# Two cross-attention layers: value projections ahead of a split-bound key, a normalisation in three parts, output projections in halves

**Profiler page.** One profiled execution on the slowest core, in us unless ns is written; L12 is line 12 of the kernel. 1 busy time (PEld: TensorE's weight loads), 2 busy tenths in 40 slices (PEclk: granted clock), 3 DMA queues, 4 the chain that ended last, 5 costly groups with the idle time before them and its releaser, 6 DMA issues.

```text
span 1614.6 us, 42314 instructions
## 1 busy us (share of the span) xinstructions
PE 1531.3 (95%) x17920; PEld 1157.8 (72%) x17920; DVE 905.5 (56%) x2276; ACT 587.3 (36%) x1194; POOL 680.8 (42%) x662
## 2 busy tenths in 40 slices
PE   6998899998999989998999989999899998999797
PEld 4776677776787667776778767776677776776665
DVE  4355335686267743677256762567535774466463
ACT  3233223442344323443234432444234442344133
POOL 1143134562356423564245622455225642346354
PEclk9998799999999999999999999999999999999699
DMA  8754231345214660355513553144601563022210
GB/s 301 280 186 140 103 135 59 111 155 204 91 59 147 213 224 8 116 159 174 201 52 115 170 171 143 60 138 159 212 7 60 169 206 139 19 80 72 86 46 24
DMA packets 117289, 209.64 MB, mean 130 GB/s; under 512 B 9725, under 2 KB 90493, under 8 KB 116509
## 3 DMA queue, kind: packets, MB, share of 16 engines
q1 hardware_dynamic: 116988, 206.60, 37.6%
q10 hardware_dynamic: 112, 0.34, 0.1%
HBM read 153.96 MB, written 76.57 MB: 143 GB/s over the span
## 4 chain that ended last, share of the span: by engine, by line
PE 85%; DVE 8%; DMA 3%; issue 2%; POOL 1%; ACT 0%; POOLq 0%; SPq 0%; ACTq 0%; DVEq 0%
PE sc_ps L740 21%; PE job_ps L663 17%; PE job_ps L676 16%; PE pv_ps L761 11%; PE max_ps L700 10%; PE job_ps L776 4%; PE job_ps L787 4%; DVE max_ps L974 3%; DVE xt_lo L961 2%; PE job_ps L804 2%; DVE norm L1076 1%; DMA max_keys<-mask_rows 1%; POOL rstd L1189 1%; DMA weights<-in_Wk0T_dram 1%; DMA weights<-in_Wv0T_dram 1%
## 5 line engine op out<-in xcount | busy, mean ns | idle before, releaser
L974 DVE CUSTOM_DVE_ANT_0 max_ps<-max_ps,bias_row 112x500 f32<-112x500 f32 x768 | 506.9, 701 | 366.0 <-PE max_ps L700 365.4
L930 ACT ACTIVATE probs<-sc_ps 125x448 f32<-125x448 f32 x768 | 381.2, 543 | 441.5 <-PE sc_ps L740 413.0
L1178 POOL TENSOR_TENSOR acc<-acc,probs 125x448 f32<-125x448 f32 x384 | 443.3, 1180 | 130.1 <-ACT probs L930 130.1
L1178 POOL TENSOR_TENSOR acc<-probs 125x448 f32<-125x448 f32 x128 | 146.8, 1169 | 429.4 <-ACT probs L930 429.4
L740 PE MATMUL sc_ps<-max_rows,max_keys 64*125 64x224 f32 x1536 | 235.2, 273 | 2.6 <-DVE max_rows L986 1.4
L761 PE MATMUL pv_ps<-probs,vals 125*32 125x112 f32 x6144 | 230.2, 268 | 0.5 <-ACT probs L930 0.5
L663 PE MATMUL job_ps<-xt_hi,wk_hi 128*128 128x500 f32 x384 | 166.8, 434 | 31.2 <-DVE xt_lo L961 31.2
L740 PEld LDWEIGHTS sc_ps<-max_rows,max_keys 64*125 64x125 f32 x1536 | 179.5, 189 | 8.6 <-DMA max_keys<-mask_rows 3.4
L870 ACT ACTIVATE key_hi<-job_ps,cols 128x500 fp32r<-128x500 f32 x96 | 65.3, 680 | 292.8 <-PE job_ps L663 211.7
L761 PEld LDWEIGHTS pv_ps<-probs,vals 125*32 125x32 f32 x6144 | 136.1, 110 | 45.3 <-issue 1.4
L676 PE MATMUL job_ps<-wv_hi,xt_hi 128*125 128x512 f32 x384 | 160.7, 418 | 3.5 <-DVE xt_lo L1050 1.3
(11 more groups left out here) (92 smaller groups left out, 2455.8 us busy)
## 6 DMA issues: line engine op xcount, KB each, us to landing
vals<-in_ctx_dram SPq DMA_DIRECT2D x32, 750.0 KB
context_turned<-in_ctxT_dram SPq DMA_DIRECT2D x7, 3000.0 KB, 18.4
mem_hi<-context_hi SPq DMA_DIRECT2D x28, 750.0 KB, 6.0
xt_lo<-context_turned SPq DMA_DIRECT2D x21, 1000.0 KB, 5.2
context_hi<-xt_hi SPq DMA_DIRECT2D x21, 1000.0 KB, 4.2
context_lo<-xt_lo SPq DMA_DIRECT2D x21, 1000.0 KB, 7.3
mem_lo<-context_lo SPq DMA_DIRECT2D x27, 750.0 KB, 4.5
wo<-in_Wo0T_dram SPq DMA_DIRECT2D x8, 1024.0 KB, 7.0
```

The costliest lines, as they stand in the source:

```text
L930: nc.scalar.activation(tile_of(n).rearrange("p j c -> p (j c)"), sc_ps[n % SC][0:TP, 0:W], ACT.Exp).then_inc(s_exp, 1)
L974: nc.vector.tensor_tensor_reduce(out=bank, in0=bank, in1=bias_row[:, layer, c * CW:(c + 1) * CW], scale=1.0, scalar=FLOOR, op0=ALU.add, op ...
L1178: nc.gpsimd.tensor_tensor(acc[0:TP, h, :], first, probs[0:TP, n % RING * W:(n % RING + 1) * W], ALU.add).then_inc(s_acc, 1)
```

**Starting point.**

- Time, median of 3: 1618.05 us (1613.28 to 1620.53)
- Profiled execution: 1616.43 us, span 1614.6 us
- TensorE busy: 1531.3 us (95%), granted clock 0.963
- VectorE / ScalarE / GpSimd busy: 905.5 / 587.3 / 680.8 us
- Chain that ended last: TensorE 85%, VectorE 8%, DMA 3%, issue 2%, GpSimd 1%
- Copy of one context within the device memory (DMA issues): 3000 KB, 18.4 us from issue to landing

**Task.**

```python
def layer0(x, ctx, mask):
    Q, K, V = x @ Wq.T + bq, ctx @ Wk.T + bk, ctx @ Wv.T + bv      # 32 heads of 16
    attn = softmax(where(mask, Q K^T / 4, -inf))
    x = x + (attn V) @ Wo.T + bo
    return layernorm(x) * ln_g + ln_b
def layer1(x, ctx, mask):
    z = layernorm(x) * gamma + beta
    attn = softmax(where(mask, (z @ Wq1.T) ctx^T / 4, -inf))
    return x + (attn ctx) @ Wout.T
```

**Modification.** The order of tokens is changed in the first units, in the slots (1, 3, b) and (0, 0, d) of every turn, and in the last units. "ln" becomes three tokens with the same instructions. An output projection of 56 x 512 becomes two of 56 x 256 at the columns 0 and 64 of the array, and its sum with the residual becomes two. On SyncE the copy of context 1 moves ahead of the load of the key weights, that of context 2 behind the loads of context 1, and the load of the queries of batch 1 ahead of both.

```diff
--- before.py
+++ after.py
@@ -59,6 +59,7 @@
 PT = T // PARTS
 TAIL = 1
 ROUNDS = NC * PR
+HALF = P // 2
 TU = RG * G
 
 
@@ -73,6 +74,7 @@
 
 
 
+LN = ("centre", "scale", "normalise")
 OPEN = ["spread", "R", "max", "sum"]
 START = [V(j, 0) for j in range(6)] + [K(0, 0), K(1, 0), K(2, 0)] + [x for j in range(6, J) for x in (V(j, 0), "R")] + [K(3, 0)]
 
@@ -90,13 +92,12 @@
 
     return [((0, 0, 0), plain(("spread", K(4, 0), "R"), g1=(K(5, 0), "R"), g5=("R", K(6, 0)))),
             ((0, 1, 0), plain(g1=("R", K(7, 0)), g3=("R", K(8, 0)))),
-            ((0, 2, 0), plain(("spread", "max", K(9, 0), "sum", "R"), g1=(K(10, 0), "R"), g3=("R", K(11, 0)), g4=("R", "split", "split"),
-                              g5=("R", "split", "split", "q0"))),
-            ((0, 3, 0), plain(("spread", "max", "sum", K(0, 1), "split"), g1=("R", "split", V(0, 1), "split"), g2=("R", "split", K(1, 1), V(1, 1)),
-                              g3=("R", "split", V(2, 1), "split"), g4=("R", "split", "split", K(2, 1)), g5=("R", V(3, 1), "R"))),
-            ((0, 0, 1), [["max", "sum", V(4, 1)], group(V(5, 1), ("out", 0, 0)), group(V(6, 1), "ln", V(7, 1)),
-                         group("z", V(8, 1), "Q1"), group("spread", V(9, 1), "R", V(10, 1), "R"),
-                         group("R", V(11, 1), "R", K(3, 1), "R", "R")])]
+            ((0, 2, 0), plain(("spread", "max", K(9, 0), "sum", "R"), g1=(K(10, 0), "R"), g3=("R", K(11, 0)), g4=("R", "split", "split", "q0"),
+                              g5=("R", "split", "split"))),
+            ((0, 3, 0), plain(("spread", "max", "sum", "split", "split", K(0, 1)), g1=("split", "split", "R", V(0, 1)),
+                              g2=("split", "split", "R", K(1, 1), V(1, 1)), g3=("split", "split", "R", V(2, 1)), g4=("R", K(2, 1)), g5=("R", V(3, 1), "R"))),
+            ((0, 0, 1), [["max", "sum", V(4, 1)], group(V(5, 1), ("out", 0, 0), *LN), group(V(6, 1), V(7, 1), "z"),
+                         group("Q1", "spread", V(8, 1), "R", V(9, 1), "R"), group("R", V(10, 1), "R"), group("R", K(3, 1), "R", V(11, 1))])]
 
 
 def turn_of(b):
@@ -108,9 +109,9 @@
             ((0, 2, c), plain(g5=("R", K(11, c)))),
             ((1, 2, b), plain(g2=("R", "split"), g4=("R", "split"), g5=("R", ("out", 1, b - 1)) if b else ("R",))),
             ((0, 3, c), plain(g1=("R", "split"), g2=("R", "split", "q0"), g3=("R", "split"), g4=(V(0, d), "R", "split"), g5=("R", K(0, d)))),
-            ((1, 3, b), plain(OPEN + ["split"], g1=(V(1, d), "R", "split", ("out", 0, c)), g2=(K(1, d), "ln", V(2, d), "R", "split", "split"),
-                              g3=("z", "R", "split", "split"), g4=(K(2, d), "Q1", "R"), g5=("R", V(3, d)))),
-            ((0, 0, d), plain(OPEN + [V(4, d)], g1=(V(5, d), "R"), g2=(V(6, d), "R", V(7, d)), g3=(V(8, d), "R"),
+            ((1, 3, b), plain(OPEN + ["split"], g1=(V(1, d), "R", "split", ("out", 0, c)), g2=(K(1, d), *LN, V(2, d), "R", "split", "split"),
+                              g3=("z", V(3, d), "split", "split", "R"), g4=(K(2, d), "Q1", "R"), g5=("R", V(4, d)))),
+            ((0, 0, d), plain(g1=(V(5, d), "R"), g2=(V(6, d), "R", V(7, d)), g3=(V(8, d), "R"),
                               g4=(V(9, d), "R", V(10, d)), g5=("R", V(11, d), K(3, d))))]
 
 
@@ -118,8 +119,8 @@
 
     c = b + 1
     rest = [((0, 3, c), plain(g5=("R", ("out", 1, b - 1)))),
-            ((1, 2, b), plain(g2=("R", ("out", 0, c)), g3=("ln", "R"), g4=("z", "R"))),
-            ((1, 3, b), [["max", "Q1", "sum", "spread"], group("R"), group("R"), group("R"), group("R"), group("R", "R")]),
+            ((1, 2, b), plain(g2=("R", ("out", 0, c)), g3=(LN[0], "R", LN[1]), g4=("R", LN[2]), g5=("z", "R", "Q1"))),
+            ((1, 3, b), plain()),
             ((1, 0, c), plain(g5=("R", ("out", 1, b)))), ((1, 1, c), plain()), ((1, 2, c), plain()),
             ((1, 3, c), [["max", "sum"]] + [group()] * (G - 1))]
     head = turn_of(b)[:4]
@@ -414,6 +415,7 @@
                     sp.wait_ge(s_wcopy, 16)
                     sp.dma_start(wv_lo[:, :, :].bitcast(F32), by_rows(w_dram[0])).then_inc(s_wv, 16)
                     sp.dma_start(w_dram[1], Wk0T).then_inc(s_wcopy, 16)
+            sp.dma_start(ctx_dram[1], ctxT[1]).then_inc(s_ctx, 16)
             sp.wait_ge(s_wcopy, 32)
             sp.dma_start(wk_lo[:, :, :].bitcast(F32), by_rows(w_dram[1])).then_inc(s_wk, 16)
 
@@ -511,8 +513,6 @@
                 sp.wait_ge(s_split_lo, (k + 1) * PARTS)
                 sp.dma_start(hi_dram[0, k * P:(k + 1) * P, :], xt_hi[:, k, :].bitcast(F32)).then_inc(s_kept, 16)
                 sp.dma_start(lo_dram[0, k * P:(k + 1) * P, :], xt_lo[:, k, :].bitcast(F32)).then_inc(s_kept, 16)
-            copy_ctx(1)
-            copy_ctx(2)
             load_bias(1, 0)
             sp.wait_ge(s_xout, 16)
             load_x(0)
@@ -522,10 +522,11 @@
             load_mem_hi(0, 0)
             load_mem_lo(0, 0)
             load_mem_hi(1, 0)
-            sp.wait_ge(s_ctx, 32)
+            load_q0(1)
+            sp.wait_ge(s_ctx, 16)
             for c in range(NC):
                 load_xt(1, c)
-            load_q0(1)
+            copy_ctx(2)
             behind_maxima(AT[0, 3, 0])
             load_bias(0, 1)
             keep(1, 0)
@@ -784,7 +785,9 @@
                 pe.wait_ge(s_free_dve, banks.freed(("sum", AT[layer, UL - 1, b])))
                 pe.wait_ge(s_wo, 16 * (min(WO_FOR.index(key) if key in WO_FOR else len(WO_FOR), len(WO_FOR) - 1) + 1))
                 for n in range(KT):
-                    mm = pe.matmul(bank[0:S, :], attn_of(layer, b)[:, n, :], wo[:, n, :], start=n == 0, stop=n == KT - 1)
+                    for p in range(2):
+                        mm = pe.matmul(bank[p * HALF:p * HALF + S, 0:H // 2], attn_of(layer, b)[:, n, :], wo[:, n, p * H // 2:(p + 1) * H // 2],
+                                       start=n == 0, stop=n == KT - 1, skip_group_check=True, tile_position=(0, p * HALF))
                 mm.then_inc(s_job, 1)
 
             def to_layer1(b):
@@ -820,6 +823,8 @@
                         to_layer1(banks.batch(u))
                     elif x == "Q1":
                         queries1(banks.batch(u))
+                    elif isinstance(x, str):
+                        continue
                     elif x[0] == "K":
                         project_key(x)
                     elif x[0] == "V":
@@ -1060,18 +1065,24 @@
             set_rows(0)
             dve.wait_ge(s_rows, 32)
 
-            def normalise(b, step):
+            def centre(b, step):
 
                 dve.wait_ge(s_free_dve, banks.freed(("out", 0, b)))
                 moments(0, resid[0:S, :], step)
                 step.inc(nc.vector.scalar_tensor_tensor(out=resid[0:S, :], in0=resid[0:S, :], scalar=mv[:, 0, 0:1], in1=g_row[:, :],
                                                         op0=ALU.subtract, op1=ALU.mult))
+
+            def rescale(b, step):
+
                 step.wait()
                 dve.wait_ge(s_rstd, 2 * b + 1)
                 step.inc(nc.vector.scalar_tensor_tensor(out=resid[0:S, :], in0=resid[0:S, :], scalar=rstd[:, 0, :], in1=b_row[:, :],
                                                         op0=ALU.mult, op1=ALU.add))
                 step.wait()
                 moments(1, resid[0:S, :], step)
+
+            def normalise(b):
+
                 dve.wait_ge(s_rstd, 2 * b + 2)
                 nc.vector.tensor_scalar(norm[:, :], resid[0:S, :], mv[:, 1, 0:1], rstd[:, 1, :], ALU.subtract, ALU.mult).then_inc(s_norm, 1)
 
@@ -1092,12 +1103,18 @@
                 nc.vector.scalar_tensor_tensor(out=q_lo[1][:, :, :], in0=bank, scalar=SCALE, in1=q_hi[1][:, :, :].bitcast(F32),
                                                op0=ALU.mult, op1=ALU.subtract).then_inc(s_free_dve, 1)
 
-            def projected(key):
+            def projected(key, step):
 
                 _, layer, b = key
                 dve.wait_ge(s_x1 if layer else s_x, 16 * (b + 1))
                 dve.wait_ge(s_job, banks.done(key))
-                nc.vector.tensor_tensor(resid[0:S, :], job_ps[banks.slot(key)][0:S, :], resid[0:S, :], ALU.add).then_inc(s_free_dve, 1)
+                for p in range(2):
+                    c = slice(p * H // 2, (p + 1) * H // 2)
+                    add = nc.vector.tensor_tensor(resid[0:S, c], job_ps[banks.slot(key)][p * HALF:p * HALF + S, 0:H // 2], resid[0:S, c], ALU.add)
+                    if p == 0:
+                        step.inc(add)
+                        step.wait()
+                add.then_inc(s_free_dve, 1)
 
             step = Steps(dve, s_dve)
             pieces = 0
@@ -1121,8 +1138,12 @@
                             pieces += 1
                         elif x == "q0":
                             queries0(UNITS[u][2] + 1)
-                        elif x == "ln":
-                            normalise(b, step)
+                        elif x == "centre":
+                            centre(b, step)
+                        elif x == "scale":
+                            rescale(b, step)
```

(12 more changed lines are left out.)

**Forecast.** TensorE, busy for 95% of the span and carrying 85% of the chain, was taken to bound the kernel. Terms 26 + 14 + 26 + 6 + 5 - 10 = 67 us less gave about 1551 us, range 1530 to 1582.

**Effect.** Change in run time: -4.4%.

The kernel after takes 1544.97 us (median of 4, 1541.45 to 1546.18), the kernel before 1616.63 us beside it (median of 4). The ratio is 0.9564, 95% interval 0.9549 to 0.9578: about 70 us less.

What follows compares the result with a forecast made beforehand.

Steps and rivals of the forecast that it cites:

- The waits for the splits: Steady turns, third key projection of the next batch: about 26 of 31.2 us waiting goes, plus 14 us of slow projection.
- The output projections in halves: Each output projection, 3.59 us, falls to an estimated 2.0 as two column groups overlap; 1.6 saved sixteen times, 26 us.
- The strongest rival: VectorE truly limits the steady stretch, so waits reappear at neighbouring rounds; with its other parts about 1630 us; slower: chance 0.03.
- Its other two parts: Halves do not overlap and issue limits them, 8 us more; the early copy costs its full 18 us.
- The normalisation in the last units: Last turn: normalisation spread over rounds, so 6 of the 6.9 us wait for it go.
- The earlier query load and query split of batch 1: Batch 1's query load and query split come earlier, freeing some 5 us.
- The early copy of context 1: Start: copy ahead of the key weights delays their load and draining of the first value projections; 10 us charged.

**Why the prediction was right, and where it was wrong.**

The forecast was 1551 us, 67 us less; measured were 1544.97 and about 70 us less. The main cause is that, of the 10.2 us gained in each of the last three steady turns, 6.8 come from keeping TensorE supplied ahead of the key projection that waits for its splits (4.2 us less idle time, 2.0 us less for this projection at twice the clock, some 0.5 us elsewhere), and 3.4 from output projections at twice the pace. With the halves undone the kernel took 1571.7 us; with the two value projections of a turn in their old slots it took 1570.0; both against 1545.

**The waits for the splits, forecast at 26 us of idle time and 14 us of slow projections, 40 together.** Right. In the kernel before, the third key projection of each turn waited 4.3 us for VectorE's last split and then took 5.03 us in the mean of the six; the slowest took 5.25 at a granted clock of 0.53, which is 1.2 GHz for nearly all of it, where its neighbours took 2.93. In the kernel after the sum of the waits is 4.2 us instead of 31.2, 27.0 less, and the projection takes 2.99 us at a clock of 1.00, 2.4 GHz: six times 2.0 is 12 us. Together that is 39 us. Of the 27.0 us, 5.7 lay in the first units, where the new order takes the splits earlier, and not in the turns. Two moves share the gain of a turn. The value projection ahead of the wait is worth 4.0 to 5.3 us in the last three turns: without it the wait came back at 2.4 us and the projection took 4.5 us in four turns and 5.37 in two. The round of maxima behind the splits is worth some 1.4 us a turn when the value projection is there (1551.9 us with it ahead of the value projection and the splits), as VectorE then reaches the splits sooner. The two don't add up to 6.8 exactly, as each shortens the same wait: with the old slots of the value projections and the new place of the maxima, 2.8 us a turn of it were left (191.25 us before, 185.05, and 3.4 for the halves). The Trainium skill says in "TensorE: Matmul & The Clock Gate", Part 1, "What's actually happening", that the slow state is the default and that activity releases it. The trace agrees: 0.56 us of work in 4.8 us stood before the fall to 0.53, and the clock held where work was put there. Busy time alone did not always bring it back: in the last units, with their old order, TensorE was busy for all of 16 us, 7.0 of them with the 32 small products of the queries, at a clock of 0.51.

**The output projections in halves, forecast at 1.6 us each and 26 us together.** Right, a little low. One took 3.59 us in 8 instructions and now takes 1.87 in 16. With the halves alone the old kernel took 1588.3 us, 25.5 less; with the halves undone the new one took 29 more. Sixteen times 1.72 is 27.5. So the saving is TensorE's own time and depends little on the order. The Trainium skill says in "TensorEngine Tiling (Array Packing)", "When to Use Tiling", that a stationary operand of 64 columns or less allows two column tiles. The trace agrees with two side by side: 56 columns here, and 1.87 is 0.52 of 3.59.

**The strongest rival, that VectorE limits the stretch and the waits come back nearby.** It did not happen. The halves alone left the wait for the splits at 27.4 us, less than before, and in the kernel after no wait near the place grew beyond 0.7 us. Its other two parts did not come either: the halves overlap, and the early copy cost 8.6 us and not 18.

**The normalisation in the last units, forecast as 6 of 6.9 us of wait.** This step failed in its reading. The sum of these waits fell only to 6.2 us, since one of 3.0 us is left in the last units and one of 3.2 us arose in the first units, at 215 us, where the second layer's queries are now wanted right behind. There they took 7.01 us against 3.51 before, at half the clock. Still the last units gained 9.1 us by their order (183.6 us against 192.7 with the old order), more than the wait itself: behind the shorter gap less work runs at half the clock. In the old order it was 23 us at a clock of 0.50 to 0.51; in the new one the clock is at 0.99 from 1462 to 1472 us, and the normalisation had ended 17 us before that stretch. I had counted the wait and not what it does to the clock, which I had counted elsewhere.

**The earlier query load and query split of batch 1, forecast at 5 us.** This step failed: the stretch gained what was forecast, but for the most part by something else. From the end of unit 3 to that of unit 5 the kernel before took 104.4 us, the kernel after 96.2, which is 8.2 us less, 1.7 of them from one output projection in halves. The first of the two units won 10.9 us. Two waits for splits, 2.5 and 3.1 us, are gone, as the splits now stand ahead of the rounds of maxima, and the three key projections take 10.5 us instead of 14.0, since two of them no longer run at half the clock. That is 9.1 of the 10.9 us, and some 1.8 are left for the earlier queries. The forecast had read its 5 us from a row in which GpSimd, and not TensorE, stands still for 4.91 us; TensorE waited 1.6 us for what followed, and that wait is gone. The second unit lost 2.8 us net, at the new wait for the normalisation. The query load was not moved by itself in any run, so its share stays an estimate from these rows.

**The early copy of context 1, forecast at 10 us of loss.** Right: with the copy alone put back it took 1536.4 us, 8.6 us less. The copy delays the load of the key weights (14.81 us on the chain, 8.54 before), ScalarE can't read the value projections until it has made the high part of those weights, and TensorE waits 5.5 us for it. That wait too is paid twice. In the kernel after the granted clock is 0.83 from 32 to 52 us, and the first 48 value products take 12.90 us against 11.44. Nothing later in the kernel wanted the copy earlier: with the copy put back no time was lost again behind the start.

The forecast added up to 67 us. Measured one by one the steps are 25.5 to 29 us for the halves, 39 for the splits and the projections behind them, 9 for the last units and -8.6 for the copy, 65 to 69 us in all. The 1 to 5 us that are left of the 70 lie in the first units and in small differences, and were not separated. So the sum came out this near in part by luck: the last units gave 3 us more than forecast, and the query load some 3 less.

**What to carry to other kernels.**

Where an engine with a clock that follows its activity waits for a few microseconds, price the wait with the work right behind it: here 4.3 us of wait cost 6.0 to 6.5, and behind a wait of 7 us the next 23 us ran at half speed. Independent work that is due soon anyway is the cheapest filler, and it belongs directly ahead of the wait; the helper engine's own order (splits ahead of maxima) is worth a look as well. A product with few stationary columns (56 here) can be cut along its streamed side and run as two side by side, and a bulk copy that nobody awaits should not be put ahead of a load that opens the kernel.

**What the runs showed of the hardware.**

- Two matrix products of 56 columns at the columns 0 and 64 of the array overlapped nearly fully: 16 instructions of 256 columns took 1.87 us where 8 of 512 took 3.59.
- Behind a wait of 2.4 us the next 5.4 us were granted a clock of 0.50, while waits of 0.7 us left it at 1.00. Of the same wait in six turns, two had the projection behind it at 5.37 us and four at 4.5. Behind waits of 1.8 us for the maxima both are seen in the kernel after: 0.50 to 0.52 for the next 3 us at 189, 1472 and 1503 us, and 1.00 at 1521 us.
- The queries of the second layer, 32 products, took 3.51 us at the full clock and 7.01 at 0.50.
- A copy of 3 MB within the device memory, issued ahead of a load of 1 MB, made that load land in 14.81 us instead of 8.54; with the copy put back it landed in 8.2.
